# Cross attention: the order in which SyncE issues the loads of keys and values

### Which function is being tuned?

```python
    x = x + _L0_xattn_ref(_layernorm(x, axis=-1), ctx_1024)
    ...
    x = x + _L1_xattn_ref(_layernorm(x, axis=-1), ctx_1024, ctx_1024, ..., mask_BxS2_bf0, fside_SxS2_0, ...)
    x = x + _L1_attn_ref(...)
    x = x + _L1_ffn_ref(...)

    # in _L1_xattn_ref, B=32, T=64, S=256, E=256, H=16, D=16
        q = (query @ Wq.T + bq).reshape(B, T, H, D).transpose(0, 2, 1, 3)
        k = (key @ Wk.T + bk).reshape(B, S, H, D).transpose(0, 2, 1, 3)
        v = (value @ Wv.T + bv).reshape(B, S, H, D).transpose(0, 2, 1, 3)
        scores = jnp.einsum('bhtd,bhsd->bhts', q, k) * scale
        scores = scores + attn_mask[None, None, :, :]
        scores = jnp.where(pad, -jnp.inf, scores)
        probs = jax.nn.softmax(scores, axis=-1)
        out = jnp.einsum('bhts,bhsd->bhtd', probs, v)
        out = out.transpose(0, 2, 1, 3).reshape(B, T, E)
        return out @ Wo.T + bo
```

### What was edited?

The loop of SyncE is split into two functions with the same transfers and the same waits for free buffers. The keys of batches 0 and 1 go first, then the weights of the output projection and its small tables; from then on mask and keys of batch n are issued, and behind them the values of batch n - 2.

```diff
-            for n in range(NP):
+            def keys(n):
                 t, p = divmod(n, 2)
                 if t:
                     sp.wait_ge(m["pad_ready"], n - 1)
...
                 if t:
                     sp.wait_ge(m["s_made"], n - 1)
                 sp.dma_start(kT[:, p], kT_scr[t, p]).then_inc(kT_in[p], 16)
-                if n == 1:
-                    sp.dma_start(wo[:], a["L1_xattn_WoT"].rearrange("(c p) f -> p c f", p=P)).then_inc(m["wo_in"], 16)
...
-                    sp.dma_start(bo[:], a["ca_bo"].partition_broadcast(P)).then_inc(m["wo_in"], 16)
+
+            def vals(n):
+                t, p = divmod(n, 2)
                 if t:
                     sp.wait_ge(m["pv_made"], n - 1)
                 sp.dma_start(v[:, p], v_scr[t, p]).then_inc(v_in[p], 16)
+
+            keys(0)
+            keys(1)
+            sp.dma_start(wo[:], a["L1_xattn_WoT"].rearrange("(c p) f -> p c f", p=P)).then_inc(m["wo_in"], 16)
...
+            sp.dma_start(bo[:], a["ca_bo"].partition_broadcast(P)).then_inc(m["wo_in"], 16)
+            for n in range(2, NP + 2):
+                if n < NP:
+                    keys(n)
+                vals(n - 2)
```

More of the change, by code:

```diff
@@ L1651, in _ @@
                 sp.dma_start(kT[:, p], kT_scr[t, p]).then_inc(kT_in[p], 16)
-                if n == 1:
-                    sp.dma_start(wo[:], a["L1_xattn_WoT"].rearrange("(c p) f -> p c f", p=P)).then_inc(m["wo_in"], 16)
-                    sp.dma_start(bv[:], a["ca_bv"]).then_inc(m["wo_in"], 16)
-                    sp.dma_start(sel[:], a["ca_sel"]).then_inc(m["wo_in"], 16)
-                    sp.dma_start(own[:], a["ca_own"]).then_inc(m["wo_in"], 16)
-                    sp.dma_start(bo[:], a["ca_bo"].partition_broadcast(P)).then_inc(m["wo_in"], 16)
+            def vals(n):
+                t, p = divmod(n, 2)
                 if t:
@@ L1660, in _ @@
                 sp.dma_start(v[:, p], v_scr[t, p]).then_inc(v_in[p], 16)
+            keys(0)
+            keys(1)
+            sp.dma_start(wo[:], a["L1_xattn_WoT"].rearrange("(c p) f -> p c f", p=P)).then_inc(m["wo_in"], 16)
+            sp.dma_start(bv[:], a["ca_bv"]).then_inc(m["wo_in"], 16)
+            sp.dma_start(sel[:], a["ca_sel"]).then_inc(m["wo_in"], 16)
+            sp.dma_start(own[:], a["ca_own"]).then_inc(m["wo_in"], 16)
+            sp.dma_start(bo[:], a["ca_bo"].partition_broadcast(P)).then_inc(m["wo_in"], 16)
[3 more added lines that the diff above has]
+                vals(n - 2)
         @block.tensor
```

### What does the profiler show before the change?

The page is one execution under the profiler, slowest core; times in us unless marked ns, Lnnn a source line. Parts: engine busy times, 40 slices in busy tenths (PEclk is TensorE's granted clock), DMA queues, the critical chain, the costliest instruction groups (busy, mean ns, idle before and its releaser), DMA issues. The chain is left out here.

```text
span 2066.6 us, 34023 instructions
## 1 busy us (share of the span) xinstructions
PE 1496.8 (72%) x12979; PEld 1038.9 (50%) x12983; DVE 1065.7 (52%) x2303; ACT 640.4 (31%) x1316; POOL 395.9 (19%) x522
## 2 busy tenths in 40 slices
PE   5668989899467325999956777755899997495018
PEld 3335847657255313666634555644677675242003
DVE  4367577494832366111124666652455557545971
ACT  2243433434111100121115666542222222234441
POOL 0026134080400003233312333320000000001500
PEclk9868588796766555999977999877999999698559
DMA  9304013130220130244322222214100100000001
GB/s 314 131 11 122 34 41 124 32 102 33 41 83 22 41 130 20 64 128 128 74 51 74 69 66 66 62 33 145 24 21 20 41 21 21 0 0 0 0 0 41
DMA packets 127077, 125.60 MB, mean 61 GB/s; under 512 B 46417, under 2 KB 108257, under 8 KB 125922
## 3 DMA queue, kind: packets, MB, share of 16 engines
q1 hardware_dynamic: 100386, 91.28, 14.8%
q10 hardware_dynamic: 20416, 24.12, 3.4%
q0 software_dynamic: 6144, 8.39, 2.2%
HBM read 83.92 MB, written 31.46 MB: 56 GB/s over the span
## 5 line engine op out<-in xcount | busy, mean ns | idle before, releaser
L1776 ACT ACTIVATE ca_prob<-ca_lg,ca_mn 128x256 f32<-128x256 f32 x256 | 127.3, 499 | 83.7 <-DVE ca_mn L1888 83.7
L2427 POOL TENSOR_SCALAR ff_u<-ff_u 128x2048 f32<-128x2048 f32 x6 | 34.5, 5748 | 550.7 <-ACT ff_u L2400 550.7
L1888 DVE CUSTOM_DVE_ANT_0 ca_lg<-ca_ps,ca_amb 128x256 f32<-128x256 f32 x256 | 93.3, 416 | 67.7 <-PE ca_ps L1680 67.7
L1472 PE MATMUL ex_ps_h<-ex_xiT,moe_w 128*128 128x512 f32 x256 | 114.2, 605 | 1.3 <-DVE ex_xiT L1516 1.3
L1483 PE MATMUL ex_ps_y<-moe_w,ex_hT 128*128 128x256 f32 x512 | 112.4, 380 | 0.9 <-ACT ex_hT L1504 0.9
L1483 PEld LDWEIGHTS ex_ps_y<-moe_w,ex_hT 128*128 128x128 f32 x512 | 96.6, 190 | 15.8 <-issue 2.9
L1504 ACT ACTIVATE ex_hT<-ex_ps_h,moe_b 128x512 f32<-128x512 f32 x64 | 44.0, 687 | 176.2 <-PE ex_ps_h L1472 176.2
L1680 PE MATMUL ca_ps<-ca_kT,ca_qm 32*128 32x256 f32 x512 | 47.1, 490 | 63.4 <-issue 57.7
L2364 PE MATMUL ff_ps<-main_xnT,main_ffn_wT 128*128 x192 | 84.2, 601 | 6.1 <-DVE main_xnT L2464 6.1
L2031 PE MATMUL sa_ps<-sa_xu,sa_wq 128*128 128x256 f32 x256 | 63.9, 407 | 29.8 <-DVE sa_xu L2162 15.0
L2354 PE MATMUL ff_ps<-main_consts,ff_col 128*1 128x128 f32 x5 | 1.8, 351 | 115.1 <-DVE ff_col L2440 115.1
(11 more groups left out here) (355 smaller groups left out, 3388.7 us busy)
## 6 DMA issues: line engine op xcount, KB each, us to landing
moe_w<-in_L_ffn_W_dram SPq DMA_DIRECT2D x16, 1024.0 KB, 8.1
xa_ctxT<-in_ctxT_dram SPq DMA_DIRECT2D x32, 256.0 KB, 5.1
xa_ctxN<-in_ctx_dram SPq DMA_DIRECT2D x16, 512.0 KB, 6.3
kT_scr<-dn_kT ACTq DMA_DIRECT2D x16, 512.0 KB, 4.2
v_scr<-dn_v ACTq DMA_DIRECT2D x16, 512.0 KB, 4.9
ca_kT<-kT_scr SPq DMA_DIRECT2D x32, 256.0 KB, 3.5
ca_v<-v_scr SPq DMA_DIRECT2D x32, 256.0 KB, 2.6
sa_vs<-sa_v SPq DMA_DIRECT2D x16, 512.0 KB, 5.3
```

Source lines behind the costliest of these rows:

```text
L1472: mm = nc.tensor.matmul(ps_h[:, k % 4, :], w1[:, p, f, k * P:(k + 1) * P], xiT[:, p, f, :], start=(f == 0), stop=(f == DC - 1))
L1776: nc.scalar.activation(prob[:, n % 2, j], lg[:, n % 2, j], ACT.Exp, bias=mn[:, n % 2, j:j + 1], scale=-1.0, accum_out=sums[:, n // 2 % 2, ...
L1888: nc.vector.tensor_tensor_reduce(lg[:, n % 2, j], ps[:, j % 4, j // 4 * S2:(j // 4 + 1) * S2], amb[:, n % 2], 1.0, 3e38, ALU.add, ALU.min, ...
```

### How fast was the old version?

| | |
|---|---|
| time, median of 3 runs | 2064.82 us (2059.55 to 2069.77) |
| profiled execution: its own time | 2068.42 us |
| profiled execution: span | 2066.6 us |
| TensorE matmuls busy | 1496.8 us, 72% |
| VectorE busy | 1065.7 us, 52% |
| ScalarE busy | 640.4 us, 31% |
| mean granted clock of TensorE | 0.81 |
| loads of keys and of values in the stage | 32 and 32, of 256 KB |
| the scores of the stage | first at 1097.3 us, last at 1365.4 us |

### Faster or slower?

The kernel now needs 3.4% less time.

| | before | after |
|---|---|---|
| time, median | 2063.96 us (4 runs, 2059.55 to 2069.77) | 1993.23 us (4 runs, 1991.81 to 1995.44) |
| ratio | | 0.9657, 95% interval 0.9631 to 0.9683 |
| profiled span | 2066.6 us | 1990.8 us |
| mean granted clock of TensorE, whole span | 0.81 | 0.818 |

The change gave 70.7 us. It all lies in the stage: the first matmul of the scores starts at 1097.3 us before and at 1095.2 us after, the last at 1365.4 and 1288.3 us, so 31 steps of one batch went from 268.1 us (8.65 us each) to 193.1 us (6.23 us each), 75.0 us of the 75.8 us by which the two profiled spans differ. The profiles differ by more than the medians because the profiled execution of the kernel before took 2068.42 us, 4.5 us above its median.

What follows compares the result with a forecast made beforehand. The prediction took the scores' wait for keys to bound cross attention: 57.7 us of wait plus up to 22 us of clock, less new waits of some 1.5 us a pair, give back about 57 us. It predicted 2008 us, range 1988 to 2030.

Steps and rivals of the forecast that it cites:

- The wait for the keys is on the path and goes: Cross attention, TensorE ahead of the scores: waits for keys queued behind values sum to 57.7 us, all on the path, and go.
- Values held behind the keys might come late: SyncE's queue: values n-2, behind keys n and its two waits, hold TensorE as long as keys did, giving 2065 us.
- The clock gives a second gain: TensorE after the idle wait: slow transposes and matmuls lose roughly 1.5 us a pair, up to 22 us in 15 pairs.
- I estimate a pair at 13.3 us: Cross attention: two batches, 17.3 us before, take 13.3 us after; 15 pairs give back about 57 us.
- new waits of some 1.5 us a pair: Cross attention: chains hidden before surface as waits of some 1.5 us a pair, taking most of what the clock gives.
- The chains that the prediction named: ScalarE's exponentials and copy of transposed weights, VectorE's scaling and copies ahead of the next logits, now hidden, stand against the gain.
- the 57 us forecast: Whole gain forecast for 15 pairs of batches in cross attention, about 57 us, giving 2008 us.
- The other two terms: TensorE's wait for the keys, 57.7 us, and the matmuls slowed by the clock, up to 22 us.
- The prediction's sum by pairs: Cross attention: a pair at 13.3 us for 17.3 us, over 15 pairs, stated to give back about 57 us.

Runs made afterwards that it cites:

- the stand-in: Masks moved ahead, plus a second load of the same mask, read by nothing, ahead of the keys, against the kernel before: 2065.28 us, ratio 1.0054.

### Why was the prediction right, and by how much it was off?

**Main cause.** The change made the kernel 70.7 us faster (0.9657, interval 0.9631 to 0.9683), because the loads of the next keys and mask no longer stand behind a wait that is not theirs. Before, SyncE stood 227.1 us at the values' buffer, issued mask and keys behind it, and TensorE waited up to 3.2 us a batch for the keys, 57.7 us in all; after the change that wait is gone. A kernel that kept a lead of one batch instead of two (1997.58 beside 2058.42 us) needed 194.0 us for the 31 steps of the scores, beside 193.1 with two and 268.1 before: what counts is that keys and mask leave the place behind the newest values. As an estimate, the clock is some 17 us of it, which is what a kernel gained whose wait was only filled with matmuls (17.1 us, below), and the wait the other 54 us.

**The wait for the keys is on the path and goes.** Right. The prediction took 57.7 us off; the idle time of TensorE ahead of the scores fell by 59.6 us (63.4 to 3.8). What had been hidden behind it came to 8.3 us of new waits.

**Values held behind the keys might come late.** This way to no gain did not come about. No wait for values is among the waits after; idle time ahead of the weighted values is 0.9 us before and after.

**The clock gives a second gain.** Right as a mechanism, and about the size forecast. The prediction put it at up to 22 us, from one turn in which eight transposes took 1.97 us for 1.09 and the matmuls behind them were slow too. The same matmuls took 24.6 us less in the stage (transposes 81.8 to 72.4, scores 47.1 to 38.5, weighted values 41.2 to 34.6), and the granted clock in the stage went from 0.88 to 1.00 of 2.4 GHz. That this one turn stood near the mean of 1.6 us a pair of batches was luck: of 29 waits 12 were followed by transposes at 1.09 us, and waits near 2.2 us went both ways. As a cause of its own it was shown with the loads left as they were: matmuls that nobody reads, put into the wait, kept the clock at 1.00 and made the kernel 17.1 us faster (0.9922, interval 0.9895 to 0.995), with filling and idle time together at 62.1 us. With a filling that ran some 1.2 us past the keys' landing there was no gain (0.9993). The Trainium skill, "TensorE: Matmul & The Clock Gate" (HAM oscillation — how this bites in real kernels), describes a kernel whose every tile starts on a slow clock, since a DMA wait comes ahead of it. By that rule the change ends the slow starts with the waits; the trace agrees in that the seventeen groups of eight transposes that took 1.60 to 1.97 us are gone with the waits and their clock is 1.00, and it differs in that twelve of the 29 waits before the change were followed by transposes at 1.09 us.

**The step that was mis-sized.** "I estimate a pair at 13.3 us [...] as new waits of some 1.5 us a pair take most of what the clock gives." A pair is two batches. It measured 12.46 us (two times 193.1 / 31). New idle time ahead of the transposes was 8.3 us in all, 0.5 us a pair. The chains that the prediction named did come up, as waits for the copies of the transposed weights (VectorE's 6.3 us, ScalarE's 5.5 us), but the 1.5 us a pair, 22.5 us in 15 pairs, was worked out from no row. Most of the copies run under TensorE's matmuls. 22.5 less 8.3 is 14.2 us, about the whole difference between the 57 us forecast and the 70.7 us measured. The other two terms were low by 1.9 us (the wait) and 2.6 us (the clock), and the trace that they are held against is of an execution 4.5 us above its median, which about makes up for them. The prediction's sum by pairs is also off by itself: 17.3 less 13.3 us over 15 pairs gives 60 us, not 57; it is the sum of the terms, 57.7 + 22 - 22.5, that gives 57. After the change TensorE is busy 175.8 of 187.0 us in the stage, and so it is now what bounds it.

**What the prediction did not see: the mask had a price of its own.** It treated mask and keys as one load. Moving the masks alone, with the keys still behind the values, gave 45.0 us (2013.45 beside 2058.42 us), since the keys then followed the values by 0.36 us and not 0.84 and landed in 3.0 us and not 3.5. In the traces that took 33.3 us of idle time ahead of the scores (63.4 to 30.1 us) and 23.1 us of matmul time (170.1 to 147.0 us), at a granted clock of 0.99. Putting a second load of the mask back ahead of the keys took all of it back (2065.28 beside 2054.03 us), so it was not the mask's early arrival. Moving the keys alone gave only 26.6 us (2031.85 beside 2058.42 us): GpSimd then stood at the late mask, and the scaling weights behind it came late to TensorE, 26.7 us in 15 waits. Both had to move for the whole gain. I had expected the opposite of the two halves, nearly nothing from the masks and most from the keys.

### What carries over to other kernels?

Loads issued in order by one engine share every wait: put a load whose buffer comes free early ahead of one whose buffer comes free late, and look for this where the issuing engine stands long at one line while another engine idles for a load programmed behind it. A small load ahead of the critical one isn't free: here its place ahead of the keys cost 45.0 us over 31 steps. Where TensorE waits a little in each turn, look at the matmuls behind the wait too, as here they took 24.6 us longer than at full clock.

### What I had not expected of the hardware

- The mask is 128 rows of 256 bytes. Its issue (0.43 us) ahead of the keys, and its transfer beside theirs, went with a landing of the keys of 3.5 us for 3.0; in the changed kernel, where the mask goes some 3 us ahead of them (1211.96 and 1215.09 us), it is 2.6 us. With a lead of one batch, where the mask is again just ahead, it is 3.4 us, and costs nothing as nobody waits.
- A shorter wait paid twice. In one turn with an odd batch the wait was 2.27 us, or 2.39 with the stand-in, and the granted clock of the stage 0.88 and 0.90; with the masks alone moved these were 0.95 us and 0.99. So about 1 us taken out of the way to the keys in each batch gave 45 us over 31 steps.
- The clock did not fall at every wait. In the kernel before, waits of 2.15 and 2.17 us left the eight transposes at 1.09 us, and waits of 1.99 and 2.01 us were followed by scores at 2.09 us for 1.15.
- A 128x128 fp32 matmul that isn't a transpose stands in the trace as two, 0.235 us together (3.29 us for 14), where a transpose of that size is one, 0.136 us (1.09 us for 8).
